# Attention: queries, keys and values share one PSUM bank, and the scores rotate over three

### Which function is being tuned?

```python
def _L2_gnn_ref(h, W, adj):          # h (32, 256, 128), W (128, 384), H = 4
    qkv = h @ W
    qkv = qkv.reshape(Bn, Nn, 3, H, HEAD_DIM).transpose(2, 0, 3, 1, 4)
    q, k, v = (qkv[0], qkv[1], qkv[2])
    mask = jnp.where(adj == 0, -jnp.inf, 0.0)
    scores = jnp.einsum('bhid,bhjd->bhij', q, k) / np.sqrt(HEAD_DIM) + mask
    attn = jax.nn.softmax(scores, axis=-1)
    out = jnp.einsum('bhij,bhjd->bhid', attn, v)
    return out.transpose(0, 2, 1, 3).reshape(Bn, Nn, OUT_DIM)
x = _layernorm(x + _L2_gnn_ref(x, L2_gnn_W, adj), axis=-1)
```

### Which lines change?

Queries are made at step 0, keys at step 3, values at step 5 and copied in the same step, all through bank 0. Bank 1, no longer used by keys, joins banks 3 and 4 for the scores: `S_BANK` gives each unit its bank, and `S_BACK` how many units ago that bank was last used, which sets the wait for it.

```diff
--- before.py
+++ after.py
@@ -230,11 +230,14 @@
 
             return j // 2 % 2, j // 4, j % 2
 
-        Q_AT, K_AT, V_AT, V_COPY_AT = 1, 2, 6, 7
+        Q_AT, K_AT, V_AT, V_COPY_AT = 0, 3, 5, 5
         V_BANKS = (0, 1, 4, 5)
 
         S_LAG, EXP_LAG, TURN_LAG, RC_LAG, AV_LAG, RC_COPY_LAG, OUT_LAG = 4, 5, 7, 6, 9, 10, 11
         ACT_TURNS = (1, 4, 6)
+
+        S_BANK = {2: 3, 3: 4, 4: 1, 5: 3, 6: 4, 7: 1, 0: 3, 1: 4}
+        S_BACK = {j: next(n for n in range(1, 9) if S_BANK[(j - n) % 8] == S_BANK[j]) for j in range(8)}
 
         def turned(j, by_act):
 
@@ -791,7 +794,7 @@
                             dve.wait_ge(s["tp"], 8 * t0 + (j0 - 7))
                         dve.sem_inc(s["max_on"], 1)
                         for h in range(2):
-                            ins = dve.tensor_tensor_reduce(pr(j0)[:, h * N:(h + 1) * N], bank[3 + j0 % 2][:, h * N:(h + 1) * N],
+                            ins = dve.tensor_tensor_reduce(pr(j0)[:, h * N:(h + 1) * N], bank[S_BANK[j0]][:, h * N:(h + 1) * N],
                                                            mbias[:, r, h, :], -1.0, -NEG, ALU.add, ALU.min,
                                                            den[:, j0, h:h + 1])
                         ins.then_inc(s["mx"], 1)
@@ -827,7 +830,7 @@
                                 for g in range(2):
                                     dve.wait_ge(s[f"stk{g}{u}"], k * 96)
                                 dve.wait_ge(s["al"], 4 * t - 4)
-                            dve.scalar_tensor_tensor(spl[:, u, 2 * x + 1, :], bank[x][:, :], scale,
+                            dve.scalar_tensor_tensor(spl[:, u, 2 * x + 1, :], bank[0][:, :], scale,
                                                      spl[:, u, 2 * x, :].bitcast(F32), ALU.mult, ALU.subtract)\
                                 .then_inc(s[lo], 1)
             over(dve, T, 3, attend, 4)
@@ -1103,7 +1106,7 @@
                                 for g in range(2):
                                     act.wait_ge(s[f"stk{g}{u}"], k * 96)
                                 act.wait_ge(s["al"], 4 * t - 4)
-                            act.activation(spl[:, u, 2 * x, :], bank[x][:, :], ACT.Copy, scale=scale)\
+                            act.activation(spl[:, u, 2 * x, :], bank[0][:, :], ACT.Copy, scale=scale)\
                                 .then_inc(s[hi], 1)
             over(act, T, 3, attend, 4)
             norm("3")
@@ -1376,19 +1379,19 @@
                             if x == 0 and past(t, 2):
                                 pe.wait_ge(s["v_c"], t - 1)
                             elif x == 0 and past(t, 1):
-                                for name in ("q_hi", "q_lo"):
-                                    pe.wait_ge(s[name], t)
-                            if x == 1 and past(t, 1):
                                 for name in ("k_hi", "k_lo"):
                                     pe.wait_ge(s[name], t)
-                            mm(bank[x][:, :], wqkv[:, x * D:(x + 1) * D], xs_r(u)).then_inc(s[done], 1)
+                            if x == 1:
+                                for name in ("q_hi", "q_lo"):
+                                    pe.wait_ge(s[name], t + 1)
+                            mm(bank[0][:, :], wqkv[:, x * D:(x + 1) * D], xs_r(u)).then_inc(s[done], 1)
                     if j == 3 and isinstance(t, int) and t == 0:
                         pe.wait_ge(s["ln2"], T)
                     old = older(t, u, k, 1, T)
                     if j == V_AT and old:
                         tv, uv, _ = old
                         if inside(t, T):
-                            for name in ("q_hi", "q_lo"):
+                            for name in ("k_hi", "k_lo"):
                                 pe.wait_ge(s[name], t + 1)
                         else:
                             pe.wait_ge(s["v_c"], tv)
@@ -1403,9 +1406,9 @@
                         if j0 in (0, 2):
                             pe.wait_ge(s[f"stk{hp}{u0}"], k0 * 96 + 96)
                             pe.wait_ge(s["al"], 4 * t0 + (2 * hp + 2))
-                        if j0 >= 2 or past(t0, 1):
-                            pe.wait_ge(s["mx"], 8 * t0 + (j0 - 1))
-                        o = bank[3 + j0 % 2]
+                        if j0 >= S_BACK[j0] or past(t0, 1):
+                            pe.wait_ge(s["mx"], 8 * t0 + (j0 - S_BACK[j0] + 1))
+                        o = bank[S_BANK[j0]]
                         for h in range(2):
                             ins = mm(o[:, h * N:(h + 1) * N], stk[:, u0, 0, 2 * hp + h, b * N + r * P:b * N + (r + 1) * P],
                                      stk[:, u0, 1, 2 * hp + h, b * N:(b + 1) * N])
```

### What did one profiled run look like?

One profiled execution on the slowest core, in us unless ns is written; L12 is line 12 of the kernel. 1 busy time (PEld: TensorE's weight loads), 2 busy tenths in 40 slices (PEclk: granted clock), 3 DMA queues, 4 the chain that ended last, 5 costly groups with the idle time before them and its releaser, 6 DMA issues.

```text
span 877.6 us, 16915 instructions
## 1 busy us (share of the span) xinstructions
PE 807.7 (92%) x4890; PEld 624.1 (71%) x4890; DVE 677.2 (77%) x1648; ACT 644.4 (73%) x1473; POOL 210.1 (24%) x266
## 2 busy tenths in 40 slices
PE   7999998988999899999997778999999998999895
PEld 7974337988778689998785326666666764599895
DVE  4878796766798978877668966888888886666784
ACT  3656595555897777867554577999999996857697
POOL 5620001110000202000006615445544530106400
PEclk9999999999999999999999798999999999999999
DMA  5350001000000000000000007566555630000023
GB/s 145 105 213 0 1 0 49 1 0 1 25 1 0 25 1 1 1 1 1 1 0 1 0 18 170 112 136 138 128 117 121 143 73 0 1 1 2 13 85 97
DMA packets 37797, 42.26 MB, mean 48 GB/s; under 512 B 5360, under 2 KB 23920, under 8 KB 37232
## 3 DMA queue, kind: packets, MB, share of 16 engines
q1 hardware_dynamic: 36320, 41.17, 18.7%
q10 hardware_dynamic: 1296, 0.42, 0.2%
q0 software_dynamic: 128, 0.00, 0.0%
HBM read 12.21 MB, written 4.19 MB: 19 GB/s over the span
## 4 chain that ended last, share of the span: by engine, by line
PE 52%; DVE 19%; ACT 17%; issue 9%; SPq 1%; ACTq 1%; DMA 1%; DVEq 0%
PE bank L1176 49%; ACT ring L1073 7%; DVE ring L725 2%; ACT hl_hi L1010 2%; PE bank L1425 2%; DVE ring L760 1%; DVE hl_lo L770 1%; DVE ring L794 1%; ACT y_hi L1030 1%; ACT spl L1106 1%; DVE hl_hi L768 1%; ACT att_out L1089 1%; DVE pts L812 1%; ACT ring L991 1%; SPq L399 1%
## 5 line engine op out<-in xcount | busy, mean ns | idle before, releaser
L1053 ACT ACTIVATE ring<-bank,bl 128x512 f32<-128x512 f32 (+1 forms) x252 | 154.0, 654 | 57.7 <-PE bank L1176 56.0
L1073 ACT ACTIVATE ring<-ring,den 128x256 f32<-128x256 f32 x256 | 127.4, 502 | 15.5 <-DVE den L794 15.4
L794 DVE CUSTOM_DVE_ANT_0 ring<-bank,mbias 128x256 f32<-128x256 f32 x256 | 96.2, 417 | 27.9 <-PE bank L1176 27.8
L1176 PE MATMUL bank<-hl_hi,w_hi 128*128 128x512 f32 (+1 forms) x252 | 93.6, 372 | 3.8 <-DVE hl_lo L770 3.8
L1176 PE MATMUL bank<-hl_lo,w_hi 128*128 128x512 f32 (+1 forms) x252 | 93.5, 371 | 0.0
L1176 PE MATMUL bank<-hl_hi,w_lo 128*128 128x512 f32 (+1 forms) x252 | 93.4, 371 | 0.0
L513 POOL CAST stk<-spl 32x1024 fp32r<-32x1024 f32 x64 | 66.1, 1033 | 80.0 <-DVE spl L830 70.4
L1425 PE MATMUL bank<-ident,ring 128*128 128x128 f32 x512 | 79.2, 278 | 4.6 <-DVE pts L812 1.8
L1176 PE MATMUL bank<-stk 128*128 128x256 f32 x256 | 72.2, 365 | 7.8 <-DVE den L794 5.9
L1176 PEld LDWEIGHTS bank<-stk 128*128 128x128 f32 x256 | 41.2, 193 | 37.1 <-DVE den L794 20.8
L1425 PEld LDWEIGHTS bank<-ident,ring 128*128 128x128 f32 x512 | 58.4, 142 | 11.5 <-DVE pts L812 7.3
(11 more groups left out here) (235 smaller groups left out, 2237.9 us busy)
## 6 DMA issues: line engine op xcount, KB each, us to landing
stk<-spl SPq DMA_DIRECT2D x192, 128.0 KB, 2.4
ring<-in_x_tok SPq DMA_DIRECT2D x32, 128.0 KB, 2.3
X<-in_x_feat SPq DMA_DIRECT2D x4, 1024.0 KB, 7.9
out_x<-ring SPq DMA_DIRECT2D x32, 128.0 KB, 1.8
ring<-in_wih_t SPq DMA_DIRECT2D x4, 256.0 KB, 2.9
ring<-in_whh_t SPq DMA_DIRECT2D x4, 256.0 KB, 3.2
adjs<-in_adj SPq DMA_DIRECT2D x1, 256.0 KB, 3.0
adjt<-in_adj_t SPq DMA_DIRECT2D x1, 256.0 KB, 3.2
```

The lines of the kernel that those rows point to most:

```text
L794: ins = dve.tensor_tensor_reduce(pr(j0)[:, h * N:(h + 1) * N], bank[3 + j0 % 2][:, h * N:(h + 1) * N], mbias[:, r, h, :], -1.0, -NEG, ALU. ...
L1053: act.activation(ring[:, 2 * gate + u, 0:width], bank[2 * gate + u][:, 0:width], ACT.Tanh if gate == 2 else ACT.Sigmoid, bias=bl[:, p - 1, ...
L1073: ins = act.activation(pr(j0)[:, h * N:(h + 1) * N], pr(j0)[:, h * N:(h + 1) * N], ACT.Exp, scale=-1.0, bias=den[:, j0, h:h + 1], accum_ou ...
L1176: return pe.matmul(o, l, r, start=first, stop=last)
```

### What were the times without the change?

| | before |
|---|---|
| time, median of 3 (range) | 878.26 us (877.76 to 882.13) |
| the profiled execution's own time | 879.48 us |
| its span | 877.6 us |
| PE (TensorE matmul) busy in the span | 807.7 us, 92% |
| DVE (VectorE) busy | 677.2 us, 77% |
| ACT (ScalarE) busy | 644.4 us, 73% |
| attention scores, first and last start | 529.2 and 723.5 us |

### What was expected?

No engine was taken as full in attention; ScalarE sits nearest its limit, waiting 15.4 us for VectorE's minimums. 878.3 plus 1.5 us for rounds and 1.3 us for the fill gave near 881 us, range 873 to 887.

### Faster or slower?

New time over old: 1.0197, so slower.

| | before | after |
|---|---|---|
| time, median of 4 | 878.86 us | 897.5 us (895.97 to 898.3) |
| ratio of the times | 1 | 1.0197 (95% interval 1.0179 to 1.0214) |
| the profiled execution's own time | 879.48 us | 895.97 us |
| its span | 877.6 us | 894.2 us |
| first and last start of a scores matmul | 529.2 and 723.5 us | 534.1 and 739.5 us |

A round is measured from one copy of the values (ScalarE) to the next; the twelve rounds lie between the third copy and the fifteenth: 560.22 to 709.59 us before, 565.53 to 723.08 us after.

The account below looks back on a forecast made before the run.

Parts of the forecast that it names:

- three waits of about 0.3, 0.4 and 0.5 us: Attention rounds: ScalarE idle until VectorE's masked minimums finish, three times a round after the change, 1.1 to 1.2 us together.
- about 0.1 to 0.2 us more: Attention rounds: claimed growth of ScalarE's waits per round, from high-part copies standing at the end of its heaviest steps.
- 1.1 to 1.2 less 0.93: Attention rounds: ScalarE's forecast waits per round, in us, less its two waits in the kernel before, 0.29 and 0.64.
- 11.51 us: Attention rounds: ScalarE's work per 12.44 us round, which the prediction said the change would not remove.
- about 1.3 us: Pipeline fill: with one bank the first keys wait until the first queries are read out, hidden by nothing.
- +1.5 us: Attention rounds: total cost of ScalarE's longer waits, 0.1 to 0.2 us times some 15 rounds.
- The stated way to the other side: Attention rounds: VectorE stays ahead, two thirds of ScalarE's 15.4 us of waits go; near 868 us; faster by over 0.5%: 0.18.

### Why was the prediction wrong?

**The measured cause.** The kernel became 18.6 us slower (897.5 against 878.86 us) mainly because the low parts of queries and keys are formed late. Both are split in two: ScalarE copies a high part out of PSUM, and VectorE forms the rest, the low part, from it. ScalarE's high-part copies now stand last in two of ScalarE's heaviest steps. The minimums of the next unit on VectorE and, through the shared bank, the next matmuls and scores on TensorE all stand behind the low part. With only these two copies moved to the front of their steps, everything else of the change kept, the kernel took 880.07 us: 17.4 of the 18.6 us came back, the round fell from 13.13 to 11.92 us, and ScalarE's wait for minimums fell from 13.8 to 2.0 us in 140 us. With the new steps alone, on the old banks, the kernel took 886.34 us, with rounds of 12.92 us and a fill as short as before. So the steps make 7.3 us of the loss and the other 11 us need the shared bank as well: the fill is 4.9 us longer than in the kernel before, because there keys wait for the queries' low part in the bank they share, and each round grows by a further 0.21 us. The longer fill did not come back with the moved copies, but the shorter rounds outweigh it.

**What held.** The prediction said that ScalarE sits nearest its limit and waits for VectorE's minimums, that VectorE would stand idle behind the high-part copies, and that ScalarE would have three waits of about 0.3, 0.4 and 0.5 us a round instead of two. The trace after has waits of 0.61, of 0.35 or 0.53, and of 0.26 us, 1.2 to 1.4 us together. The mechanism of the steps was seen; its price, and what else hangs on a late low part, were not. The forecast of 881 us was on the slower side, but the prediction held a change of less than 0.5% for likelier (0.47) than a loss above it (0.35).

**The step that failed first: "about 0.1 to 0.2 us more" per round.** Measured 0.68 us, over the twelve middle rounds. One part of the miss is in the sum itself: the prediction's waits of 0.3, 0.4 and 0.5 us make 1.2 us, and 1.1 to 1.2 less 0.93 is 0.2 to 0.3 us, not 0.1 to 0.2; for fifteen rounds it then took the lower end. The rest was missing or too small:
- ScalarE's waits for minimums rose from 0.94 to 1.31 us a round (11.3 and 15.7 us in twelve rounds), by 0.37 us. Another 0.09 us a round (1.1 us in twelve) is idle time before its copies of turned tiles, which the prediction did not have.
- ScalarE also has more busy time a round, 11.73 instead of 11.51 us (140.78 and 138.11 us in twelve rounds), for the same instructions. The prediction took 11.51 us as fixed. By an estimate from the mean lengths of its instructions, about 0.1 us of this is that single ones became longer (the values' copy 606 instead of 581 ns) and about 0.1 us that neighbouring ones overlap less when there is a gap between them.
- Behind part of both stands the shared bank, which the prediction had only as a cost of the fill. In every round the values' matmuls wait for the keys' low part (0.48 us seen) with the scores behind them. With the old banks the round was 12.92 us, so the sharing costs 0.21 us a round.

**The second step: "about 1.3 us" for the fill.** Measured 4.9 us. The prediction let the first keys wait for one copy and one low part. It left out what then follows in series and was hidden before: the keys' own matmul, 1.89 us, and their high-part copy, 0.60 us. The matmul also runs at a lower clock: granted 0.55 in that stretch, where the queries' matmul, at 1.00, took 1.02 us for as much. And the same wait comes once more with the second pair, ahead of the first scores. On the lower clock: the page "TensorE: Matmul & The Clock Gate" of the Trainium skill, section "What's actually happening", says that the clock is throttled to 1.2 GHz by default and that activity releases it to 2.4 GHz; the trace agrees, since the granted clock is near its half level (0.55) in the slow matmul at 522.74 us, which stands behind 2.01 us of idle time.

**Both together.** The prediction added +1.5 us for the rounds and +1.3 us for the fill. The rounds cost 11.1 us, 8.2 of them in the twelve middle ones and 1.9 in the first, and the fill 4.9 us: +2.8 us said, +18.6 us measured. With its own waits added up correctly the prediction would have come to 882 to 884 us, still 13 us or more too low.

**The stated way to the other side** was that the third bank and the spread steps let VectorE stay ahead, near 868 us. In the change as made the third bank gave nothing: with the scores back on two banks the kernel took 897.42 us. With the copies moved first the rounds took 11.92 us, 0.53 us less than in the kernel before. So there was a gain to be had in the rounds, which the late copies hid; how much of it comes from the spread steps, from the third bank or from the moved copies by themselves was not separated.

### What carries over to other kernels?

When one engine makes a small result that another engine must take before it can go on in its own program order, try that small result first in its step, not last; here two copies of 0.6 us a round, one of them seen to move ahead of 1.5 us of other work, were worth 17.4 us. Before sharing a PSUM bank between tiles of one loop, list what must read each tile before the next may be written, and look at the fill too, where nothing hides that chain. An additional buffer helps only where the wait for it ends last: with a third score bank TensorE's waits for a free one fell from 8.7 to 2.8 us in 140 us, and the time stayed.

### What did the runs show that was not expected?

The two parts of the change are far from additive: the new steps alone cost 7.3 us, the new banks alone 34.6 us, both 18.6 us. Postponing VectorE's low part by one step, meant to free VectorE, shortened ScalarE's wait (13.8 to 8.0 us in 140 us) and still lengthened the round from 13.13 to 14.05 us, through TensorE's waits in the shared bank. The middle rounds of the kernel after alternate between about 13.03 and 13.22 us (values copied at 605.00, 618.04 and 631.26 us), while those of the kernel before are 12.44 or 12.45 us nearly throughout; the queries' low part has a longer wait in front of it in one kind (1.38 us) than in the other (1.18 us). Why it alternates was not tested.
